# Another order for a fold stage and an experts' prologue, and a 3-row matmul written with 128 rows

### Which function is being tuned?

```python
x = L0_attn_x                                   # (2, 4096, 256)
x = x + attn(layernorm(x), ...)                 # a gated recurrence, not touched by the change
def ffn(x, w_q, bn_gamma, bn_beta, keys, down_embed, up_embed):   # of layernorm(x)
    q = einsum('bnd,de->bne', x, w_q)
    q = (q - mean(q, (0, 1))) * rsqrt(var(q, (0, 1)) + BN_EPS) * bn_gamma + bn_beta
    sim = einsum('pbnhd,hkpd->pbnhk', q by halves and heads, keys)  # 2 x 8 heads x 64 keys
    sx, ix = top_k(sim[0], 8); sy, iy = top_k(sim[1], 8)
    scores, pk = top_k(sx[..., :, None] + sy[..., None, :], 8)
    indices = (ix * 64 + iy)[pk]                # 8 of 4096 experts for each head
    h = softmax(scores) * gelu(einsum('bnd,bnhkd->bnhk', x, down_embed[indices]))
    return einsum('bnhk,bnhkd->bnd', h, up_embed[indices])
x = x + ffn(layernorm(x), ...)
```

### Which lines change?

In the fold, the transposes of `down_t` move to the front on TensorE, ScalarE and VectorE and get three PSUM banks of their own; the loads of `gamma` and `beta` have their own semaphore and stand last; the means come as a 257th column of the variance's matmuls, which go by single groups, and their own 32 matmuls of one column are gone; the scale of `up` is taken after three of four products; `up_s` and `m_w` are written in another order. In the experts' prologue, the selections of the three subtiles are interleaved on all engines, and the hidden values of subtile 0 are spread among them. The constants of the similarities are in 128 rows, 125 of them zero, and the stationary ones are 128x128.

```diff
@@ fold: banks and loads
+        turn = [ps(f"ft{i}", [P, 512]) for i in range(3)]
-        LOADS = 5
+        LOADS = 3
@@ fold, scalar (its activations of down_t now stand before those of kt and wt)
+            for j in range(3):
+                product(j)
+            act.wait_ge(s_us, 1)
+            up_high(0)
+            product(3)
+            up_high(1)
+            up_high(2)
+            act.wait_ge(s_ms, 1)
+            nc.scalar.activation(m_w[:, 0], mf[:], ACT.Copy, scale=scl[:, 2:3]).then_inc(s_mh, 1)
+            up_high(3)
@@ fold, tensor
-            largest(0)
+            for j in range(NDT):
+                c, l4 = j % EG, j // EG
+                if j == 3:
+                    largest(0)
+                if j >= 3:
+                    pe.wait_ge(s_dl, j - 2)
+                for i in range(4):
+                    last = nc.tensor.transpose(turn[j % 3][:, i * P:(i + 1) * P],
+                                               stage[:, l4 * 4 + i, c * P:(c + 1) * P], ident[:])
+                last.then_inc(s_de, 1)
+
             pe.wait_ge(s_ld, 16 * LOADS)
...
             pe.wait_ge(s_v, 2)
-            for j in range(NWT):
+            for g in range(QG):
                 b = free()
-                for i in range(2):
-                    g = j * 2 + i
-                    for c in range(EG):
-                        last = nc.tensor.matmul(b[:, i * E:(i + 1) * E], fq[:, c, g * KD:(g + 1) * KD], cc[:, c, :],
-                                                start=c == 0, stop=c == EG - 1)
+                for c in range(EG):
+                    last = nc.tensor.matmul(b[:, 0:E + 1], fq[:, c, g * KD:(g + 1) * KD], cc[:, c, :],
+                                            start=c == 0, stop=c == EG - 1)
                 take(last)
-            b = free()
-            for g in range(QG):
-                for c in range(EG):
-                    last = nc.tensor.matmul(b[:, g:g + 1], fq[:, c, g * KD:(g + 1) * KD], mcol[:, c:c + 1],
-                                            start=c == 0, stop=c == EG - 1)
-            take(last)
...
                 last.then_inc(s_mm, 1)
-            largest(1)
+                if j == 2:
+                    largest(1)
@@ fold, vector
+            for g in range(QG):
+                b = full()
+                nc.vector.tensor_tensor(yw[:, g % 2], b[:, 0:E], wt[:, g, :], ALU.mult)
+                nc.vector.tensor_copy(mean[:, g:g + 1], b[:, E:E + 1]).then_inc(s_ev, 1)
                 dve.drain()
+                nc.vector.tensor_reduce(var[:, g:g + 1], yw[:, g % 2], AX.X, ALU.add)
...
             scale(2, 1).then_inc(s_us, 1)
+            up_low(0)
             dve.wait_ge(s_mf, 4)
...
+            up_low(1)
+            up_low(2)
+            dve.wait_ge(s_mh, 1)
+            nc.vector.scalar_tensor_tensor(m_w[:, 1], mf[:], scl[:, 2:3], m_w[:, 0], ALU.mult, ALU.subtract)
+            up_low(3)
@@ experts, gpsimd
-            for m in range(2):
-                sums(m)
-                decode(m)
-                lookup(m, 0)
-                lookup(m, 1)
-                routed(m)
+            sums(0)
+            decode(0)
+            lookup(0, 0)
+            lookup(0, 1)
+            sums(1)
+            routed(0)
+            decode(1)
+            lookup(1, 0)
+            lookup(1, 1)
             sums(2)
+            routed(1)
             decode(2)
@@ experts, scalar
+            for m in range(2):
+                for side in range(2):
+                    similar(m, m, side)
+            indices_out(0)
+            softmax_exp(0)
             for side in range(2):
-                similar(0, 0, side)
-            for j in range(AG):
+                similar(2, 0, side)
+            for j in range(2):
                 gelu(0, 0, j)
...
+            indices_out(1)
             expert_parts(0)
             pad(0)
+            for j in range(2, 4):
+                gelu(0, 0, j)
+            softmax_exp(1)
             folded(0)
...
             expert_parts(1)
+            turned(0, 2)
             pad(1)
+            for j in range(4, 6):
+                gelu(0, 0, j)
+            indices_out(2)
             softmax_exp(2)
+            for j in range(6, AG):
+                gelu(0, 0, j)
@@ experts, tensor
-                        last = nc.tensor.matmul(ps_s[:], ones3[:], m_c[:, cols], start=True, stop=False)
+                        last = nc.tensor.matmul(ps_s[:], ones_c[:], m_c[:, cols], start=True, stop=False)
...
             sims(0, 0, 0, 0, SIM_STEPS)
-            for j in range(AG):
+            sims(1, 0, 1, 0, SIM_STEPS)
+            hidden(0, 0, 0, 0)
+            hidden(0, 0, 0, 1)
+            sims(2, 1, 0, 0, SIM_STEPS)
+            hidden(0, 0, 0, 2)
+            hidden(0, 0, 0, 3)
+            turn(0, 6)
+            pe.wait_ge(s_rtf, 1)
+            sims(3, 1, 1, 0, SIM_STEPS)
+            for j in range(4, AG):
                 hidden(0, 0, 0, j)
...
@@ experts, vector
-            for m in range(3):
-                largest(m, m % 2)
-                indices(m, m % 2, 0, QG)
-                dve.drain()
-                best(m)
-                places(m)
-                normal(m)
-                marks(m)
-                if m < 2:
-                    experts_of(m)
+            largest(0, 0)
+            indices(0, 0, 0, QG)
+            dve.drain()
+            best(0)
+            places(0)
+            largest(1, 1)
+            normal(0)
+            marks(0)
+            indices(1, 1, 0, QG)
+            dve.drain()
+            best(1)
+            places(1)
+            experts_of(0)
+            normal(1)
+            marks(1)
+            largest(2, 0)
+            indices(2, 0, 0, QG)
+            dve.drain()
+            best(2)
             high_hot(0, 0)
             low_hot(0, 0)
+            experts_of(1)
+            places(2)
+            normal(2)
+            marks(2)
@@ build
-            sb("m_c", [3, SIMS], bf16),
-            sb("ones3", [3, P], bf16),
+            sb("m_c", [P, SIMS], bf16),
+            sb("ones_c", [P, P], bf16),
```

More of the change, by code:

```diff
@@ L936, in fold @@
 def fold(nc, fw_q, gamma, beta, keys, up, c_route, cacc, stage, res):
-    m_w, m_c, ones3, ident, down_t, up_s, iota, iotav, iotac, fold_f, sides, scl = res
+    m_w, m_c, ones_c, ident, down_t, up_s, iota, iotav, iotac, fold_f, sides, scl = res
     with ExitStack() as ctx:
@@ L954, in fold @@
         wt = sb("wt", [P, QG, E])
-        yw = sb("yw", [P, 2, 2, E])
+        yw = sb("yw", [P, 2, E])
         gam = sb("gam", [P, QG])
@@ L959, in fold @@
         mrow = sb("mrow", [1, E])
-        cc = sb("cc", [P, EG, E])
+        cc = sb("cc", [P, EG, E + 1])
         var = sb("var", [P, QG])
@@ L979, in fold @@
         bank = [ps(f"fb{i}", [P, 512]) for i in range(4)]
+        turn = [ps(f"ft{i}", [P, 512]) for i in range(3)]
         ps_mx = ps("ps_mx", [P, 512])
         s_ld = sem("f_ld")
+        s_lg = sem("f_lg")
         s_pe = sem("f_pe")
@@ L1015, in _ @@
             sp.dma_start(kn[:], keys.rearrange("h k p d -> k h p d")).then_inc(s_ld, 16)
-            sp.dma_start(gam[:], gamma.rearrange("(g p) -> p g", p=P), allow_slow_non_contiguous=True).then_inc(s_ld, 16)
-            sp.dma_start(bet[:], beta.rearrange("(g p) -> p g", p=P), allow_slow_non_contiguous=True).then_inc(s_ld, 16)
             sp.dma_start(route[:], c_route).then_inc(s_ld, 16)
+            sp.dma_start(gam[:], gamma.rearrange("(g p) -> p g", p=P), allow_slow_non_contiguous=True).then_inc(s_lg, 16)
+            sp.dma_start(bet[:], beta.rearrange("(g p) -> p g", p=P), allow_slow_non_contiguous=True).then_inc(s_lg, 16)
             sp.wait_ge(s_de, NDT)
@@ L1032, in _ @@
         def _(act):
+            act.wait_ge(s_ds, 1)
+            for j in range(NDT):
+                act.wait_ge(s_de, j + 1)
+                c, l4 = j % EG, j // EG
+                nc.scalar.activation(down_t[:, 0, c, l4 * 4:l4 * 4 + 4, :].rearrange("p a b -> p (a b)"),
+                                     turn[j % 3][:], ACT.Copy, scale=scl[:, 0:1]).then_inc(s_dh, 1)
             for j in range(NKEYT):
@@ L1041, in _, with product @@
                                      ACT.Copy).then_inc(s_ea, 1)
[L1043 to L1050, removed]
+            def product(j):
                 act.wait_ge(s_mm, j + 1)
@@ L1053, in _, with up_high @@
                 nc.scalar.activation(mf[:, c, half * 512:(half + 1) * 512], bank[j][:], ACT.Copy).then_inc(s_mf, 1)
[L1055 to L1059, removed]
+            def up_high(j):
                 ls = slice(j * ELO // NUP, (j + 1) * ELO // NUP)
                 nc.scalar.activation(up_s[:, 0, ls], stage[:, ls], ACT.Copy, scale=scl[:, 4:5]).then_inc(s_uh, 1)
+            for j in range(3):
[8 more added lines that the diff above has]
+            up_high(3)
         @block.tensor
@@ L1101, in _ @@
                 take(last)
[L1103 to L1110, removed]
             b = free()
@@ L1200, in _ @@
```

(60 more changed lines are left out.)

### Where does the old version spend its time?

One profiled execution on the slowest core, in us unless ns is written; L12 is line 12 of the kernel. 1 busy time (PEld: TensorE's weight loads), 2 busy tenths in 40 slices (PEclk: granted clock), 3 DMA queues, 4 the chain that ended last, 5 costly groups with the idle time before them and its releaser, 6 DMA issues.

```text
span 3186.1 us, 104568 instructions
## 1 busy us (share of the span) xinstructions
PE 2895.5 (91%) x39299; PEld 2090.5 (66%) x39299; DVE 2756.3 (87%) x8365; ACT 1724.1 (54%) x2869; POOL 1950.9 (61%) x2324
## 2 busy tenths in 40 slices
PE   5788888888888757499999999999999999999999
PEld 2343444343444336288888888888888888888888
DVE  4888898889898845599999999999999999999996
ACT  3333343333343222276777676776677677767664
POOL 4998999989999820255555555555545555555554
PEclk8899999989999876699999999999999999999999
DMA  4233332333232221000000000000000000000000
GB/s 150 89 100 102 91 95 87 97 103 102 91 95 81 90 65 53 17 15 23 23 23 18 21 22 23 17 21 23 23 21 18 22 23 23 18 21 22 23 15 16
DMA packets 118569, 157.74 MB, mean 50 GB/s; under 512 B 15168, under 2 KB 82656, under 8 KB 117568
## 3 DMA queue, kind: packets, MB, share of 16 engines
q1 hardware_dynamic: 118208, 152.10, 15.6%
HBM read 105.92 MB, written 33.55 MB: 44 GB/s over the span
## 4 chain that ended last, share of the span: by engine, by line
PE 55%; DVE 2%; issue 1%; POOL 0%; DVEq 0%; POOLq 0%; ACT 0%
PE ps_h L1678 7%; PE ps_a L1692 7%; PE ps_o L1703 7%; PE ps_o L1704 7%; PE ps_o L1705 7%; PE ps_h L1680 7%; PE ps_h L1679 7%; PE ps_s L1657 5%; PE ps_s L1654 1%; DVE i L1754 0%; DVE stage L1825 0%; DVE uh L1812 0%; DVEq L1816 0%; PE ps_s L1666 0%; DVE vl L1815 0%
## 5 line engine op out<-in xcount | busy, mean ns | idle before, releaser
L1491 POOL TENSOR_TENSOR gp<-stage,gp 128x512 f16<-128x512 f32 x512 | 594.1, 1161 | 883.4 <-DVE uh L1812 515.9
L1678 PE MATMUL ps_h<-ext,down_t 128*128 128x128 f16 x4096 | 715.7, 220 | 0.5 <-ACT stage L1577 0.5
L1679 PE MATMUL ps_h<-ext,down_t 128*128 128x128 f16 x4096 | 714.2, 219 | 0.0
L1680 PE MATMUL ps_h<-ext,down_t 128*128 128x128 f16 x4096 | 714.1, 219 | 0.0
L404 POOL TENSOR_TENSOR prod<-state,q_s 128x512 f32<-128x512 f32 x512 | 644.2, 1271 | 88.9 <-DVE state L708 86.8
L873 PE MATMUL o_ps<-prod,red 128*128 128x512 f32 x1024 | 563.9, 635 | 106.9 <-DVE og L638 105.0
L1577 ACT ACTIVATE stage<-ps_h,scl 128x512 f32<-128x512 f32 x512 | 351.1, 686 | 495.8 <-PE ps_h L1680 485.7
L1703 PE MATMUL ps_o<-up_s,gp 128*128 128x256 f16 x2048 | 558.5, 273 | 5.6 <-POOL gp L1491 3.6
L1704 PE MATMUL ps_o<-up_s,gp 128*128 128x256 f16 x2048 | 558.5, 273 | 0.0
L1705 PE MATMUL ps_o<-up_s,gp 128*128 128x256 f16 x2048 | 558.5, 273 | 0.0
L708 DVE TENSOR_TENSOR_SCAN state<-fb,carry,kv 128x512 f32<-128x512 f32 x320 | 401.5, 1269 | 48.4 <-POOL prod L404 34.8
(11 more groups left out here) (225 smaller groups left out, 5411.0 us busy)
## 6 DMA issues: line engine op xcount, KB each, us to landing
v_d<-v_dram SPq DMA_DIRECT2D x192, 256.0 KB
v_s<-v_p SPq DMA_DIRECT2D x192, 64.0 KB, 2.0
x_in<-in_L_attn_x SPq DMA_DIRECT2D x16, 512.0 KB, 3.9
v_dram<-v_f SPq DMA_DIRECT2D x16, 512.0 KB, 3.1
x_res<-in_L_attn_x SPq DMA_DIRECT2D x16, 512.0 KB, 6.3
x2t_dram<-x2t SPq DMA_DIRECT2D x16, 512.0 KB, 3.6
x_dram<-x SPq DMA_DIRECT2D x16, 512.0 KB, 4.4
exs<-x2t_dram SPq DMA_DIRECT2D x64, 128.0 KB, 2.0
```

The source lines that it names most:

```text
L1491: nc.gpsimd.tensor_tensor(gp[i][:, 1, :, ts], gh[i][:, j], gp[i][:, 0, :, ts], ALU.subtract).then_inc(s_gl, 1)
L1678: nc.tensor.matmul(out_k, down_t[:, 0, c, l, :], xt[i][:, 0, c, :], start=c == 0, stop=False)
L1679: nc.tensor.matmul(out_k, down_t[:, 0, c, l, :], xt[i][:, 1, c, :], start=False, stop=False)
L1680: last = nc.tensor.matmul(out_k, down_t[:, 1, c, l, :], xt[i][:, 0, c, :], start=False, stop=c == EG - 1)
```

### How fast was the old version?

| what | value |
|---|---|
| median of 3 runs (lowest, highest) | 3185.77 us (3185.33, 3185.87) |
| the profiled execution: its time, its span | 3189.09 us, 3186.1 us |
| mean granted TensorE clock | 0.945 |
| busy share of the span: PE, DVE, ACT, POOL | 91%, 87%, 54%, 61% |
| fold, first to last instruction | 1171.1 to 1285.6 us |
| in it, TensorE's wait for the five loads, up to 1184.1 us | 2.1 us |
| prologue of the experts, up to the first gate (`gh`, L1825) | 1285.8 to 1355.6 us |
| window 1540 to 1700 us: PE, DVE, ACT, POOL busy | 159.92, 146.75, 112.05, 81.13 us |

### Did it help?

Run time went down by 1.4%.

The changed kernel takes 3140.64 us (median of 4 runs, 3139.71 to 3141.45), the kernel before 3185.63 us (3185.33 to 3185.87). The ratio is 0.9859, with a 95% interval of 0.9842 to 0.9876: faster by 45.0 us, where 34 was forecast.

A forecast was written before the change was run, and what follows sets the result against it. TensorE was taken to bound the periods, order and waits the fold, VectorE's waits for exponentials the prologue. Gains of 17, 14 and 3 us sum to 34: 3185.8 - 34 = 3152 us, range 3141 to 3167.

The forecast's parts named there:

- The constants' matmul: Periods: switches between 3 and 128 rows cost 0.29 us in each of 60 periods with similarities, 17 us to gain.
- The periods' term: Periods, where TensorE sets the time: 0.29 us saved in each of 60 periods, 17 us.
- The fold's term: Fold, where order and waits set the time: banks 7, loads about 2, means 4, later order about 1; together 14 us.
- Three banks instead of two for the down table: Fold, down table: an estimated 0.9 us a step instead of 1.34, times 16, 7 us gained.
- The wait for all five loads: Fold: not waiting for all loads first gives about 2 us.
- the means: Fold: the means' matmuls hold VectorE until 1241.95 us though the power ended at 1237.75; 4 us to gain.
- the later order: Fold: the later order gives about 1 us.
- The prologue's term: Experts' prologue: the new order hides VectorE's first wait for the exponentials; only 3 us gained.
- The waits for the exponentials: Prologue: of VectorE's 13.4 us, waits of about 6 and 7 us remain behind GELUs and table loads.
- The forecast's other way: Wider weight load offsets switches, exponentials hold VectorE 18 us more in prologue: about 3187 us; same 0.04, slower 0.02.

### Why the direction was right and the gain too small

The change made the kernel 45.0 us faster (3185.63 to 3140.64 us), where 34 us and 3152 us were forecast. Two parts carry the gain: the new fold, 17.3 to 19.3 us by the profiles, and the constants' matmul with 128 rows, 18.4 us. The new prologue adds 7.1 to 8.75 us. All three were forecast to gain, and the terms of the fold and of the prologue were too small. What failed is the count of what ends a wait: in the prologue the waits for GpSimd's lookups stood at nothing, in the fold the transposes of keys and query weights, and in the periods the longer starts of some loop iterations.

**The constants' matmul was sized rightly.** TensorE sets the 64 periods, busy for 160.00 us of a window of 160. Each period with similarities has two matmuls of 3 rows among matmuls of 128 and 64 rows, and each change of depth delays the next start by 0.08 to 0.11 us at a granted clock of 1.00. The forecast read 0.29 us a period from the starts; with 128 rows the ordinary period went from 28.66 to 28.35 us, 0.307 us, which is 18.4 us in 60 periods (17 forecast). The 128 rows alone, without the rest, gave the same 28.35 us and a kernel that was 21.5 us faster. That the change of depth is what costs, and not the small depth, is shown by the same matmul with 64 rows: behind the gate matmuls, which have 64 rows too, it starts 0.08 us sooner, the other starts stay within 0.02 us of where they were, and the period is 0.09 us shorter.

The Trainium skill's page "TensorEngine Tiling (Array Packing)", section "Tiling Modes", states that switching the tiling mode drains TensorE. A delay of 0.08 to 0.11 us for each change of depth agrees with that, if 3, 64 and 128 rows are three modes; no run here shows the mode itself.

**The periods' term left out the starts of the loop iterations, 5 us of the profile.** In the profile of the kernel before, 17 of 57 periods are longer than the others by 0.24 to 0.54 us, 5.1 us in all, each at the first gate matmuls of a loop iteration; after the change there is none. The forecast took one ordinary period and multiplied. These delays belong neither to the constants nor to the prologue: with the 128 rows alone 10 such periods were left, with the prologue alone 15, with the new fold alone none. What the fold does to them is to move the loop: it drops 32 matmuls from TensorE's instructions. With 32 unread matmuls put into the fold's end, the kernel before lost all of its longer periods and the changed kernel got 9 of them. The traces point to the arrival of instructions: all five kernels with longer periods moved 328 packets of instructions, of 16 KB each, the three without 300 or 301, about one fewer for each loop iteration. No run delayed a packet alone, so this is an agreement of eight traces and not a test. Whether the times hold the 5 us in full is open. With the 32 matmuls the kernel before came out 1.7 us faster (0.9993, interval 0.9984 to 1.0003) and the changed one the same.

The Trainium skill's page "Runtime: NRT & Kernel Launch", section "Instruction fetch mechanics", says that a taken branch whose target is not at hand has to wait for the fetch of its block. The additional packets and the dependence on the loop's place fit that; but the pause stands behind the 55th gate matmul of the iteration and not at the branch, so what the section says does not cover it as it stands.

**The fold's term was too small: 14 us forecast, 19.3 us measured in the changed kernel's profile, 17.3 with the new fold alone.** Three banks instead of two for the down table were put at 0.9 us a step instead of 1.34. At a granted clock of 0.50 that came true, 0.89 us; the changed kernel's VectorE did 13 steps in 9.78 us at 0.96, 0.75 us each and without a wait. The old fold, which one profile shows at 1.00, took 1.11 us a step there and 111.3 us in all, 3.4 us less than the 114.7 of before with the same order. So part of the 19.3 us is likely the clock's: with the new fold alone the granted clock was 0.75 over the table, where the changed kernel had 0.86, and 0.86 instead of 0.91 in the variance's matmuls, and the gain was 2 us less. From the first ScalarE step to VectorE's last the table takes 13.2 us instead of 20.6: 7.4 us, near the 7 forecast. What was left out is the transposes of the keys and query weights with their copies. They took 9.0 us ahead of the table (1184.1 to 1193.1 us); now they take 7.2 (1197.2 to 1204.4), at a granted clock of 1.00 instead of 0.67, and 1.6 of these run beside the table's tail; the clock was 1.00 there in all three profiles of the new fold. So 3.4 us more were gained (9.0 - 5.6), which the forecast had not counted. The wait for all five loads gave 1.9 us (2 forecast), the means 4.4 up to the products (4), the later order 1.9 (1). The new fold alone shortened the stage by 17.3 us and the kernel by 22.2.

**The prologue's term failed most: 8.75 us measured, 3 forecast.** The waits for the exponentials came out as forecast, 12.3 us against "about 6 and 7". But the gain was taken from them alone, and the order's other effect put at nothing. Before, VectorE also waited twice for GpSimd's lookups, 6.3 us in all, since each selection ended with them; the interleaved order does another subtile's selection meanwhile, and that wait is gone. The new prologue alone shortened the stage by 7.1 us. About 1.6 us more in the profile of the changed kernel come from the first similarities: their wait was 8.7 us, and 10.0 to 10.3 us in the seven other profiles. TensorE's granted clock there, before and after, stretch by stretch (window, its length, busy time of PE, PEld, DVE, ACT and POOL, granted clock, DMA share, GB/s):

```profile
1288.00:1295.50 7.50, 6.81 (x20) 2.28 (x21) 0.00 (x0) 0.89 (x2) 0.00 (x0) 0.50 0.10 32
```

```profile
1272.00:1275.50 3.50, 3.17 (x7) 0.88 (x7) 0.00 (x0) 0.24 (x1) 0.00 (x0) 0.55 0.23 69
1275.50:1283.00 7.50, 5.62 (x35) 2.66 (x36) 4.60 (x44) 2.10 (x4) 1.09 (x5) 1.00 0.06 17
```

Before, both halves of the first similarities ran at 0.50, the lower level of 1.2 GHz; after, the second half ran at the full 2.4 GHz. The same code with 32 matmuls more ahead of it waited 10.1 us, so this is the moment of the rise and no sure gain of the order.

**The forecast's other way did not happen.** It feared that wider weight loads would cost what the changes of depth did, and that the exponentials would hold VectorE back. Behind the 128-row constants the similarities start after 0.21 us, as behind any other matmul of 512 columns, and VectorE's wait for the exponentials shrank by 1.1 us.

The three stages gain 51.5 us in the two profiles, and the unchanged attention part came out 3.3 us longer after, within the 5 us by which it varies from profile to profile; that leaves 48.2. The profiled execution of before took 3189.09 us, 3.5 over its median, which is about what is left between 48.2 and 45.0; which stage holds it can't be told. The sizes that the single parts showed, 17.3, 7.1 and 18.4 us, sum to 42.8; the 2.2 us from there to 45.0 can't be divided between the clock and the longer periods.

### What carries over to other kernels?

Where TensorE bounds a loop, a matmul of few rows among deeper ones cost two changes of depth here, 0.08 to 0.11 us each; zero rows up to its neighbours' depth took both away and cost no time that the traces show. Count a reordering by all waits of the engine that sets the stage, not by one of them: here a smaller one, 6.3 us for GpSimd, gave most of the gain. List a loop's periods one by one before multiplying one of them: here 17 of 57 were longer with the same work in them. Compare a stage's time between two profiles only with the granted clock beside it.

### What was not expected of the hardware?

The length of code ahead of a loop shows in the loop's profile: 32 matmuls more or less on TensorE ahead of it made the first gate matmuls of an iteration take 0.96 us throughout or, in up to 17 of 57 periods, 0.15 to 0.54 us more. The profile's count of instruction packets tells the two apart: 300 or 301 packets against 328.

A change from 64 to 3 rows costs about as much as one from 128 to 3 (0.08 and 0.09 us at the granted clock of 1.00), and leaving 64 rows for 128 as much as leaving 3 (0.30 to 0.32 us to the next start, where 0.21 is the matmul itself).
